# Spectral convolution on one core: frequency mixing by tiles of four rows and half the output channels

## The chip, the core and the metric

The kernel runs on one core of one Trainium2 chip. The core has five engines that run side by side and meet at semaphores: TensorE (PE in the rows; its weight loads have a row of their own, PEld), VectorE (DVE), ScalarE (ACT), GpSimd (POOL) and SyncE (SP). SP and ACT also issue DMA transfers, each into a queue of its own (q1 is SP's, q10 is ACT's); both queues are worked off by the same 16 DMA engines. The metric is the device time of one launch in microseconds (us). Lower is better.

## The reference

The input x is float32 of shape (32, 64, 128, 128): batch, channel, height, width. The kernel computes a group normalisation, a spectral convolution and a residual sum:

```python
# x: (32, 64, 128, 128)
g = x.reshape(32, 32, 2, 128, 128)                     # 32 groups of two channels
x_n = (g - mean(g)) / sqrt(var(g) + 1e-5)
x_freq = rfft2(x_n, norm='ortho')                      # (32, 64, 128, 65)
x_seg = x_freq[:, :, :64, :]                           # 64 row frequencies: 4 heads of 16
w = weights_real + 1j * weights_imag                   # (4 heads, 64 in, 64 out, 16, 65)
out_top = einsum('bihxy,hioxy->bohxy', x_seg, w)       # the mixing: a 64x64 complex product
                                                       # for each of 64*65 frequencies
x_out = irfft2(pad(out_top), norm='ortho')
return x + x_out + bias
```

## The kernel before, in words

The kernel has three stages, with the spectrum in device memory between them.

**Stage 1** takes one batch entry and 16 channels at a time (128 units). SP loads a unit, DVE computes statistics, PE transforms rows (L854) and columns (L867), ACT scales, and SP stores the spectrum `f_spectrum` by groups of eight batch entries (`store_f`, L262).

**Stage 2** is the mixing. It runs over 32 tiles. A tile is two row frequencies kx with all 64 output channels. The names are:

- `w_sb[:, slot]`, two slots in `wring`: the weights of a tile. Partitions 0 to 63 are the real parts by input channel (loaded by SP, L288), partitions 64 to 127 the imaginary parts (loaded by ACT, L800). In device memory one input and output channel has 16 x 65 numbers in a row, so a tile of two kx takes runs of 130 numbers, 520 bytes.
- `planes[:, 0]` and `planes[:, 1]`, in `arena`: the spectrum of four kx each (two tiles), real parts below, imaginary parts above (L314, 4160 KB). `planes[:, 2]` is built from them: DVE negates the imaginary half (L616), ACT copies the real half (L778). Input `[:, s]` and `[:, 2]` side by side give the real and the imaginary result in one matmul of 64 columns (32 batch entries times two).
- `mix_pair`: for each of 5 groups of 13 column frequencies y, PE does 26 matmuls (L922), 13 y times two kx. The stationary operand is `w_sb[:, slot, :, k*KY + y]`, 64 output channels read with a stride of 130 numbers; the results of the two kx go to partitions 0 to 63 and 64 to 127. A float32 matmul stands in the trace as two weight loads and two matmul instructions, so a group has 52 of each.
- The results are copied from PSUM to `g_st` (two buffers), group 0 by DVE (L637), groups 1 to 4 by ACT (L793). DVE also takes the largest weight of the tile in four TENSOR_REDUCE (L595), after its copy of group 0. PE does not begin group 4 until these four are done (`w_seen`), since the buffer of weights is given back with the end of group 4.
- `mix_turn` on SP: it waits for the end of a tile's last group, loads the real weights of the tile after next (L288), after every second tile the planes of four kx (L314), then waits for the copies and stores the tile to `g_spectrum` in two DMAs of 64 partitions (L332).

At the border of stages 1 and 2 SP alone issues the first two tiles' weights, both parts (L288), and the first planes in pieces (`load_first`, L321), with the last stores of the spectrum behind them in the program.

**Stage 3** goes by quads: four output channels, all batch entries. SP loads `g3` from `g_spectrum` (`load_g3`, four DMAs of 128 rows, L396) and x again (`load_x3`, L309); PE does the inverse transform over rows (L947) and, in float16 with a correction term, over columns (L959); ACT and DVE split it (L833, L696), DVE adds x (L707), SP stores (L401). The first `load_g3` waits for the stores of all tiles.

The order of work on each engine is the order in which its block is written; nothing is scheduled by a planner.

## Time and profile before

| | |
|---|---|
| Time, median of 3 runs | 2928.74 us (2926.74 to 2934.28) |
| The profiled execution, its own time | 2933.31 us |
| Its span, first to last instruction | 2931.3 us |
| PE busy in the span | 2416.1 us (82%) |
| PEld busy | 2333.1 us (80%) |
| DVE busy | 1599.6 us (55%) |
| ACT busy | 1095.4 us (37%) |
| Bytes read, written in device memory | 541.53 MB, 270.53 MB |

How to read it: an engine's busy time is an average over three stages with different limits, so the stage has to be picked first, by the time at which lines L922 (the mixing) begins and ends, and then read by itself. "DMA share" is the time that packets took, summed over the 16 DMA engines and divided by 16 times the stretch; packets of one engine overlap somewhat, so that it can go above 1. A row `<- X` names what the engine waited for last.

### The profile page before, as it was taken

How to read it: one execution, taken by the hardware profiler on the slowest of the kernel's cores; microseconds unless marked ns; L12 is line 12 of the kernel's file. 1: busy time of each engine (PE TensorE's matmuls, PEld its weight loads, DVE VectorE, ACT ScalarE, POOL GpSimd, SP SyncE). 2: the span in 40 equal slices, each digit the busy share in tenths (PEclk: the TensorE clock that was granted, in tenths of full speed). 3: DMA queues.
4: the chain of work that ended last, by engine and by line, in shares of the span. 5: the costliest groups of instructions: out<-in, count | busy, mean ns of one | idle time of the engine just before them, and what ended most of it. 6: DMA issues, size and time to landing. Idle time of an engine off the chain costs nothing.

```text
span 2931.3 us, 73915 instructions
## 1 busy us (share of the span) xinstructions
PE 2416.1 (82%) x31616; PEld 2333.1 (80%) x31616; DVE 1599.6 (55%) x2262; ACT 1095.4 (37%) x1122; POOL 305.0 (10%) x1241
## 2 busy tenths in 40 slices
PE   7999999999999917556557556658998898998989
PEld 7999999999999917556457456648997798887978
DVE  5555555555555314544544544446775676766757
ACT  2444444444444404333333333322332232322323
POOL 2323332323332200000000000000000000000000
PEclk9999999999999958777768777769999999999999
DMA  6666776666776799999999999998999999999998
GB/s 198 196 190 195 227 215 199 192 192 194 226 217 196 168 211 266 301 294 329 297 291 317 308 297 312 302 281 315 382 373 341 341 367 352 370 338 340 374 345 304
DMA packets 519827, 817.18 MB, mean 279 GB/s; under 512 B 9184, under 2 KB 271328, under 8 KB 501088
## 3 DMA queue, kind: packets, MB, share of 16 engines
q1 hardware_dynamic: 396128, 748.20, 80.6%
q10 hardware_dynamic: 123360, 63.90, 9.2%
q8 instruction: 281, 4.60, 0.7%
q14 instruction: 58, 0.48, 0.1%
HBM read 541.53 MB, written 270.53 MB: 277 GB/s over the span
## 4 chain that ended last, share of the span: by engine, by line
PE 66%; DMA 15%; SPq 10%; DVE 5%; issue 3%; ACT 0%; POOL 0%; DVEq 0%; ACTq 0%; POOLq 0%
PE ps L947 17%; PE ps L854 16%; PE ps L867 16%; PE ps L959 13%; DMA g_spectrum<-arena 12%; SPq L314 7%; DVE small L595 5%; PE ps L922 3%; DMA wring<-L_conv_weights_imag_dram 1%; PE ps L881 1%; SPq L288 1%; PE ps L883 1%; SPq L332 1%; PE ps L882 1%; DMA f_spectrum<-arena 0%
## 5 line engine op out<-in xcount | busy, mean ns | idle before, releaser
L922 PE MATMUL ps<-arena,wring 128*64 128x64 f32 x8320 | 527.5, 302 | 399.2 <-DVE small L595 208.6
L922 PEld LDWEIGHTS ps<-arena,wring 128*64 128x64 f32 x8320 | 519.9, 221 | 406.8 <-issue 390.5
L947 PE MATMUL ps<-tab,arena 128*64 128x128 f32 x8192 | 520.2, 280 | 88.1 <-issue 59.2
L947 PEld LDWEIGHTS ps<-tab,arena 128*64 128x64 f32 x8192 | 455.3, 140 | 117.7 <-issue 91.7
L833 ACT ACTIVATE arena<-ps,small 128x1024 f16<-128x1024 f32 x256 | 285.0, 1113 | 679.7 <-PE ps L947 679.7
L854 PE MATMUL ps<-tab,wring 128*128 128x128 f32 x4096 | 537.8, 277 | 1.5 <-issue 1.5
L752 ACT ACTIVATE arena<-ps,stat 128x390 f32<-128x390 f32 (+1 forms) x384 | 342.1, 891 | 492.9 <-PE ps L867 492.8
L867 PE MATMUL ps<-tab,arena 128*128 128x130 f32 x4096 | 522.0, 275 | 0.0
L696 DVE SCALAR_TENSOR_TENSOR arena<-ps,small,arena 128x1024 f16<-128x1024 f32 x256 | 328.7, 1284 | 336.8 <-ACT arena L833 336.8
L854 PEld LDWEIGHTS ps<-tab,wring 128*128 128x128 f32 x4096 | 495.2, 193 | 1.7 <-issue 1.7
L867 PEld LDWEIGHTS ps<-tab,arena 128*128 128x128 f32 x4096 | 489.7, 191 | 0.1
L571 DVE COPY arena<-ps 128x512 f32<-128x512 f32 x256 | 177.1, 692 | 468.1 <-PE ps L854 468.1
L959 PE MATMUL ps<-inv_w,arena 128*128 128x128 f16 x6144 | 394.2, 221 | 1.3 <-DVE arena L696 1.1
L959 PEld LDWEIGHTS ps<-inv_w,arena 128*128 128x128 f16 x6144 | 349.9, 99 | 46.4 <-issue 44.7
L793 ACT ACTIVATE arena<-ps 128x832 f32<-128x832 f32 x128 | 210.9, 1689 | 392.6 <-PE ps L922 356.6
L544 DVE BATCH_NORM_STATS2 stat<-wring 128x6 f32<-128x256 f32 x1024 | 351.7, 413 | 10.8 <-DMA wring<-in_x_dram 10.8
L449 POOL TENSOR_TENSOR stat<-stat 128x2 f32<-128x2 f32 (+2 forms) x1152 | 289.2, 267 | 591.4 <-DVE stat L563 339.9
L707 DVE SCALAR_TENSOR_TENSOR wring<-ps,small,wring 128x1024 f32<-128x1024 f32 x256 | 326.7, 1276 | 0.9 <-PE ps L959 0.8
L595 DVE TENSOR_REDUCE small<-wring 128x1 f32<-128x2080 f32 x128 | 287.9, 2312 | 0.9
L616 DVE TENSOR_SCALAR arena<-arena 64x4160 f32<-64x4160 f32 (+1 forms) x33 | 74.4, 2256 | 338.9 <-DMA arena<-f_spectrum 238.0
L778 ACT ACTIVATE arena<-arena 64x4160 f32<-64x4160 f32 (+1 forms) x33 | 117.6, 3566 | 206.5 <-DMA arena<-f_spectrum 177.8
L741 ACT ACTIVATE arena<-ps 128x512 f32<-128x512 f32 x256 | 152.9, 597 | 34.7 <-PE ps L854 34.7
(34 smaller groups left out, 397.5 us busy)
## 6 DMA issues: line engine op xcount, KB each, us to landing
wring<-in_x_dram SPq DMA_DIRECT2D x128, 1024.0 KB, 14.7
out_dram<-wring SPq DMA_DIRECT2D x63, 2048.0 KB, 15.7
wring<-L_conv_weights_real_dram SPq DMA_DIRECT2D x32, 2080.0 KB, 23.8
g_spectrum<-arena SPq DMA_DIRECT2D x64, 1040.0 KB, 20.7
arena<-g_spectrum SPq DMA_DIRECT2D x64, 1040.0 KB, 16.1
f_spectrum<-arena SPq DMA_DIRECT2D x30, 2080.0 KB, 12.8
arena<-f_spectrum SPq DMA_DIRECT2D x15, 4160.0 KB, 34.8
wring<-L_conv_weights_imag_dram ACTq DMA_DIRECT2D x30, 2080.0 KB, 26.2
```

Of the source, the lines that this page charges most:

```text
L449: return nc.gpsimd.tensor_tensor(o, a, b, op)
L544: ins = nc.vector.bn_stats(st[:, s, e, g], x1[j % XR][:, 2 * g:2 * g + 2].rearrange("p c w -> p (c w)"))
L595: nc.vector.tensor_reduce(w_max[:, at:at + 1], piece, mybir.AxisListType.XY, ALU.max, apply_absolute_value=True).then_inc(w_seen, 1)
L696: nc.vector.scalar_tensor_tensor(out=low, in0=ps_v[n % 2].rearrange("p b h o m -> p (b h o m)"), scalar=v_scale, in1=high, op0=ALU.mult, o ...
L707: nc.vector.scalar_tensor_tensor(out=v, in0=ps_o[n % 2].rearrange("p b h w -> p (b h w)"), scalar=v_unscale, in1=v, op0=ALU.mult, op1=ALU. ...
L752: nc.scalar.activation(f_sb[g % 2][:, lo:hi, :, j % BI], ps_f[n][:, 0:(hi - lo) * NC].rearrange("p (q m) -> p q m", m=NC), ACT.Copy, scale ...
L833: nc.scalar.activation(v16[:, n % 2, 0].rearrange("p b h m -> p (b h m)"), ps_v[n % 2].rearrange("p b h o m -> p (b h o m)"), ACT.Copy, sc ...
L854: ins = nc.tensor.matmul(ps_t[n][:, c * P:c * P + P], x1[j % XR][:, 4 * n + c], dft_h, start=True, stop=True)
L867: ins = nc.tensor.matmul(ps_f[n][:, (q - lo) * NC:(q - lo + 1) * NC], t_sb[:, j % TR, r * KQ + q], table, start=(r == 0), stop=(r == 1))
L922: ins = nc.tensor.matmul(ps_g[(m * GPQ + n) % 4][C * k:C * k + C, y], w_sb[:, m % 2, :, k * KY + n * GK + y], planes[:, s::2 - s, 2 * (m % ...
L947: ins = nc.tensor.matmul(ps_v[n % 2][KH * r:KH * r + KH, b, :, o], g3[:, s, o, n * CB + b, r:r + KH], table.rearrange("p (h m) -> p h m", ...
L959: ins = nc.tensor.matmul(ps_o[n % 2][:, b, h], v16[:, n % 2, a, b, h], inv_w16[:, c], start=(t == 0), stop=(t == 2))
```

## The change

- A tile is now four kx and one half of the output channels, instead of two kx and all of them. The number of tiles stays 32. The halves interleave by quads: tile t of a pair has channels 8a + 4t + q, with q from 0 to 3. Both tiles of a pair use the same planes.
- The weights of a tile are read in runs of 260 numbers (1040 bytes), half as many.
- The matmul has 32 stationary columns instead of 64, and the four kx write to the four quarters of the PSUM partitions. There are twice as many matmuls (104 matmul instructions in a group instead of 52).
- `planes[:, 2]` is built once for a pair of tiles, in five pieces, one for each group, behind the copies of the pair's second tile; before, it was built in two halves, each one tile ahead.
- A tile is stored by one DMA of 128 partitions; `g_spectrum` is laid out as (half, kx, channel, part, batch and y). Stage 3 reads a quad's `g3` in eight DMAs of 64 rows, the real parts to even partitions and the imaginary ones to odd partitions.
- The imaginary half of the first weights and of the first planes is issued by ACT, inside and behind its last steps of stage 1.
- The first quad of stage 3 has channels of half 0 alone. Its `load_g3` is issued before the last tile's store, and waits for the stores of half 0.
- The bias comes in 16 small DMAs, as two columns, and is added to two tiles instead of one.

```diff
-    NQ = KX // 2
+    OH = CO // 2
+    WK = 4
+    NQ = KX // WK * 2
...
-        g_dram = nc.dram_tensor("g_spectrum", (KX, 2, CO, B * KY), fp32, kind="Internal").ap()
+        g_dram = nc.dram_tensor("g_spectrum", (2, KX, OH, 2, B * KY), fp32, kind="Internal").ap()
...
-            def load_w(t_head, x0, slot, parts=2):
-                for r, w in enumerate((w_real, w_imag)[:parts]):
-                    src = w.rearrange("h i o x y -> h i o (x y)")[bass.ds(t_head, 1), :, :, bass.ds(x0 * KY, 2 * KY)]
-                    sp.dma_start(w_sb[C * r:C * r + C, slot], src.rearrange("h i o m -> (h i) o m"))\
-                        .then_inc(w_loaded[slot], 16)
+            def load_w(t_head, x0, t, slot):
+
+                src = w_real.rearrange("h i (a t q) x y -> h t i a q (x y)", t=2, q=OQ)
+                src = src[bass.ds(t_head, 1), t, :, :, :, bass.ds(x0 * KY, WK * KY)]
+                sp.dma_start(w_sb[0:C, slot].rearrange("p (a q) m -> p a q m", q=OQ),
+                             src.rearrange("h i a q m -> (h i) a q m")).then_inc(w_loaded[slot], 16)
...
+            def load_g3(t, s):
+
+                for o in range(OQ):
+                    for r in range(2):
+                        src = g_dram[s, :, bass.ds(t * OQ + o, 1), r].rearrange("k o m -> k (o m)")
+                        sp.dma_start(g3[r::2, s, o].rearrange("p b y -> p (b y)"), src).then_inc(g3_loaded[s], 16)
...
-                for k in range(2):
-                    dst = g_dram[bass.ds((i * BODY2 + m) * 2 + k, 1)].rearrange("k r o m -> (k o) r m")
-                    src = g_st[CO * k:CO * k + CO, m % 2].rearrange("p (r b) y -> p r (b y)", r=2)
-                    sp.dma_start(dst, src).then_inc(g_stored[m % 2], 16)
+                dst = g_dram[m % 2, bass.ds((i * 2 + m // 2) * WK, WK)].rearrange("k o r m -> (k o) (r m)")
+                sp.dma_start(dst, g_st[:, m % 2].rearrange("p n y -> p (n y)")).then_inc(g_stored[m % 2], 16)
...
                 elif m == BODY2 - 2:
-
                     load_x3(0, 0)
-                    load_x3(0, 1, 0, UB // 2)
+                    load_x3(0, 1)
                 if m % 2 and not last:
                     load_planes(i + 1, m // 2)
                 store_g(i, m)
+                if last and m == BODY2 - 2:
+                    sp.wait_ge(g_stored[0], 16 * (NQ // 2))
+                    load_g3(0, 0)
...
+            def build(i, s, n):
+
+                if n == 0:
                     dve.wait_ge(pl_loaded[s], (i + 1) * 16 + (0 if s else FIRST_PARTS))
+                wait(dve, mix_done, (i * BODY2 + s * 2 - 1) * GPQ + n + 1)
+                y = slice(n * GK, n * GK + GK)
+                nc.vector.tensor_scalar(planes[0:C, 2, :, :, y].rearrange("p k g y b -> p (k g) (y b)"),
+                                        planes[C:P, s, :, :, y].rearrange("p k g y b -> p (k g) (y b)"),
+                                        -1.0, None, ALU.mult).then_inc(pl_dve, 1)
...
+            def border(j):
+
+                if j == BODY1 - 4:
+                    free_x1(BODY1 - 5)
+                    load_imag(0, 0, 0, 0)
+                    for n in range(2):
+                        act.wait_ge(f_stored[n], 32 * (UNITS // BI - BG) // 2)
+                    load_first(slice(0, FIRST_C), slice(0, BG))
+                elif j == BODY1 - 1:
+                    act.wait_ge(f_stored[0], 32 * UNITS // BI // 2)
+                    act.wait_ge(f_stored[1], 32 * (UNITS // BI // 2 - 1))
+                    load_first(slice(FIRST_C, C), slice(0, BG - 1))
...
+            def mix_tile(i, m):
...
                 for n in range(GPQ):
+                    if m % 2 == 0:
+                        pe.wait_ge(pl_dve, (i * 2 + s) * GPQ + n + 1)
+                        pe.wait_ge(pl_act, (i * 2 + s) * GPQ + n + 1)
...
-                    for y in range(GK):
-                        for k in range(2):
-                            ins = nc.tensor.matmul(ps_g[(m * GPQ + n) % 4][C * k:C * k + C, y],
-                                                   w_sb[:, m % 2, :, k * KY + n * GK + y],
-                                                   planes[:, s::2 - s, 2 * (m % 2) + k, :, n * GK + y, :],
+                    for y in range(n * GK, n * GK + GK):
+                        for k in range(WK):
+                            ins = nc.tensor.matmul(ps_g[(m * GPQ + n) % 4][OH * k:OH * k + OH, y - n * GK],
+                                                   w_sb[:, m % 2, :, k * KY + y],
+                                                   planes[:, s::2 - s, k, :, y, :],
                                                    start=True, stop=True)
                     ins.then_inc(mix_done, 1)
```

SP at the border of stages 1 and 2, before. `wring` holds the weights, `arena` the planes.

```order
L288 DMA wring<-in_L_conv_weights_real_dram 64x64x130 [waits t_done,bn_done]
L288 DMA wring<-in_L_conv_weights_imag_dram 64x64x130
L321 DMA arena<-f_spectrum 16x4x1560 [waits f_stored1,f_stored0]
L321 DMA arena<-f_spectrum 16x4x1560
L262 DMA f_spectrum<-arena 128x2x520 [waits dc_added]
L262 DMA f_spectrum<-arena 128x14x520
L321 DMA arena<-f_spectrum 16x4x520 [waits f_first]
L321 DMA arena<-f_spectrum 16x4x520
L314 DMA arena<-f_spectrum 128x8320 [waits f_stored1]
```

The same place on SP in the changed kernel:

```order
L292 DMA wring<-in_L_conv_weights_real_dram 64x32x260 [waits t_done,bn_done]
L327 DMA arena<-f_spectrum 16x4x1560 [waits f_stored1,f_stored0]
L265 DMA f_spectrum<-arena 128x2x520 [waits dc_added]
L265 DMA f_spectrum<-arena 128x14x520
L327 DMA arena<-f_spectrum 16x4x520 [waits f_first]
L321 DMA arena<-f_spectrum 128x8320 [waits f_stored1]
```

The imaginary weights and one piece of each pair of `load_first` have left SP for ACT's queue, and the weights' shape went from 64 rows of 64 runs of 130 numbers to 64 rows of 32 runs of 260.

SP at the end of the mixing, before, from the loads behind the last tile but one:

```order
L309 DMA wring<-in_x_dram 128x4x512 [waits mix_done]
L309 DMA wring<-in_x_dram 128x4x512 x2
L332 DMA g_spectrum<-arena 64x2x2080 [waits g_act,g_dve]
L332 DMA g_spectrum<-arena 64x2x2080
L332 DMA g_spectrum<-arena 64x2x2080 [waits g_act,g_dve]
L332 DMA g_spectrum<-arena 64x2x2080
L309 DMA wring<-in_x_dram 128x4x512
L396 DMA arena<-g_spectrum 128x2080 [waits g_stored1,g_stored0]
L396 DMA arena<-g_spectrum 128x2080 x3
```

The same place on SP in the changed kernel:

```order
L316 DMA wring<-in_x_dram 128x4x512 [waits mix_done]
L316 DMA wring<-in_x_dram 128x4x512 x3
L343 DMA g_spectrum<-arena 128x4160 [waits g_act,g_dve]
L334 DMA arena<-g_spectrum 64x2080 [waits g_stored0]
L334 DMA arena<-g_spectrum 64x2080 x7
L343 DMA g_spectrum<-arena 128x4160 [waits g_act,g_dve]
L316 DMA wring<-in_x_dram 128x4x512 x4
```

The first load of `g3` now stands between the stores of the last two tiles and waits for one semaphore of the two.

ACT in the mixing, before, two tiles in a row:

```order
L778 ACTIVATE arena<-arena 64x4160 [waits mix_done,pl_loaded1]
L793 ACTIVATE arena<-ps 128x13x64 [waits mix_done,g_stored1]
L793 ACTIVATE arena<-ps 128x13x64 [waits mix_done] x3
L800 DMA wring<-in_L_conv_weights_imag_dram 64x64x130
L778 ACTIVATE arena<-arena 64x4160 [waits mix_done]
L793 ACTIVATE arena<-ps 128x13x64 [waits mix_done,g_stored0]
L793 ACTIVATE arena<-ps 128x13x64 [waits mix_done] x3
L800 DMA wring<-in_L_conv_weights_imag_dram 64x64x130
```

ACT at the same place in the changed kernel:

```order
L812 ACTIVATE arena<-ps 128x13x64 [waits mix_done,g_stored1]
L812 ACTIVATE arena<-ps 128x13x64 [waits mix_done] x3
L763 DMA wring<-in_L_conv_weights_imag_dram 64x32x260
L802 ACTIVATE arena<-arena 64x16x104 [waits mix_done,pl_loaded0]
L802 ACTIVATE arena<-arena 64x16x104 [waits mix_done] x4
L812 ACTIVATE arena<-ps 128x13x64 [waits mix_done,g_stored0]
L812 ACTIVATE arena<-ps 128x13x64 [waits mix_done] x3
L763 DMA wring<-in_L_conv_weights_imag_dram 64x32x260
```

The two long builds, one ahead of each tile's copies, became five short ones behind the copies of every second tile.

## Rows read from the trace of the kernel before

**Rows 1.** Page, part 2: granted clock and DMA share in 40 slices.

```profile
PEclk9999999999999958777768777769999999999999
DMA  6666776666776799999999999998999999999998
```

**Rows 2.** Stretches: length, busy by engine (count), clock, DMA share, GB/s.

```profile
core 0: us, PE busy (x) PEld busy (x) DVE busy (x) ACT busy (x) POOL busy (x), PEclk, DMA share, GB/s
1045.00:1065.00 20.00, 0.00 (x0) 0.00 (x0) 0.00 (x0) 0.00 (x0) 0.00 (x0) 0.50 1.22 176
1094.00:1957.00 863.00, 527.10 (x8318) 519.74 (x8320) 407.03 (x205) 323.07 (x158) 0.37 (x1) 0.76 1.08 302
1986.00:2931.00 945.00, 879.92 (x14336) 805.25 (x14336) 634.40 (x512) 285.02 (x256) 0.00 (x0) 0.96 0.98 349
1960.00:1970.00 10.00, 0.00 (x0) 0.00 (x0) 0.00 (x0) 0.00 (x0) 0.00 (x0) 0.54 0.96 209
...
2000.73:2000.83 0.10, 0.10 (x4) 0.09 (x4) 0.10 (x1) 0.00 (x0) 0.00 (x0) 1.00 1.39 582
```

**Rows 3.** DMA by packets: stretches 1112:1124, 1045:1065 and 1075:1085.

```profile
DMA packets 6455, 3.37 MB, mean 281 GB/s; under 512 B 0, under 2 KB 6454, under 8 KB 6454
...
DMA packets 6780, 3.52 MB, mean 176 GB/s; under 512 B 19, under 2 KB 6780, under 8 KB 6780
...
DMA packets 1788, 3.70 MB, mean 370 GB/s; under 512 B 22, under 2 KB 22, under 8 KB 1788
```

**Rows 4.** Waits in the stretch of the mixing: us, times, longest.

```profile
PE ps L922 <- DVE small L595: 208.6, 31, 14.8
...
PE ps L922 <- DMA wring<-L_conv_weights_imag_dram: 65.2, 8, 21.7
```

**Rows 5.** Order of time, one tile: start and length in us, ..., idle before.

```profile
1378.21 13.05 PE L922 MATMUL ps<-arena,wring 128*64 128x64 f32 x208 [5.71 <-DMA wring<-L_conv_weights_imag_dram]
1393.97 1.64 DVE L637 COPY arena<-ps 128x832 f32<-128x832 f32 x1 [3.05 <-DMA g_spectrum<-arena]
1395.64 9.00 DVE L595 TENSOR_REDUCE small<-wring 128x1 f32<-128x2080 f32 x4
...
1404.79 3.42 PE L922 MATMUL ps<-arena,wring 128*64 128x64 f32 x52 [13.52 <-DVE small L595]
```

**Rows 6.** Lines L922 and L947: duration ns min/median/max.

```profile
L922 PEld LDWEIGHTS ps<-arena,wring x8320: 196/221/247, 1094.0 to 1957.0; 128*64 128x64 f32 x199
...
L947 PEld LDWEIGHTS ps<-tab,arena x8192: 132/137/232, 1986.2 to 2922.2; 128*64 128x64 f32 x200
```

**Rows 7.** Page, part 5: the matmuls of stage 3 over rows, and the builds.

```profile
L947 PE MATMUL ps<-tab,arena 128*64 128x128 f32 x8192 | 520.2, 280 | 88.1 <-issue 59.2
L778 ACT ACTIVATE arena<-arena 64x4160 f32<-64x4160 f32 (+1 forms) x33 | 117.6, 3566 | 206.5 <-DMA arena<-f_spectrum 177.8
```

**Rows 8.** Order of time at the border of stages 1 and 2.

```profile
1026.77 26.38 SPq L288 DMA_DIRECT2D wring<-L_conv_weights_imag_dram  x1
1053.26 12.27 SPq L321 DMA_DIRECT2D arena<-f_spectrum  x2
1065.57 1.05 SPq L262 DMA_DIRECT2D f_spectrum<-arena  x2
1079.01 1.05 SPq L321 DMA_DIRECT2D arena<-f_spectrum  x2
...
1094.06 29.08 PE L922 MATMUL ps<-arena,wring 128*64 128x64 f32 x468 [63.39 <-ACT arena L778]
```

**Rows 9.** Order of time at the end of the mixing.

```profile
1953.92 3.48 PE L922 MATMUL ps<-arena,wring 128*64 128x64 f32 x52 [2.37 <-DVE small L595]
...
1971.09 2.35 SPq L396 DMA_DIRECT2D arena<-g_spectrum  x4
...
1986.25 6.22 PE L947 MATMUL ps<-tab,arena 128*64 128x128 f32 x64 [28.86 <-DMA arena<-g_spectrum]
```

**Rows 10.** DMA between the stages, 1975 to 1985.

```profile
DMA packets 687, 4.21 MB, mean 421 GB/s; under 512 B 64, under 2 KB 64, under 8 KB 220
```

189 lines of the change are left out of this document (88 added, 101 removed).

## The prediction

> **What bounds the kernel now.** I first read the slices of the page [rows 1] to find the stages: the DMA share stands at 9 or more from the moment the mixing begins, and TensorE's clock falls to 5 to 8 tenths there. So in the mixing TensorE is short of work while the DMA engines are not. The table of stretches confirms it [rows 2]: from 1094 to 1957 us PE is busy 527 of 863 us, DVE 407, ACT 323, at a DMA share of 1.08, which is full, since packets of one engine overlap. All 302 GB/s that pass are needed once each: 136 MB of weights, 68 MB of planes, 68 MB of results, 272 MB in all (shapes of the reference; 2080 KB for each of 64 weight transfers, 4160 KB for each of 16 planes, 2080 KB for each of 32 tiles). The packets say why a full DMA moves only 302 GB/s [rows 3]. With weights alone on both queues, 6455 packets of 520 bytes passed in 12 us, 281 GB/s; a store in runs of 2080 bytes over 128 partitions reached 370 GB/s; between the stages loads of long runs reached 421 GB/s [rows 10]. The waits [rows 4] name DVE's reductions as what PE waits for most (208.6 us), but in order of time [rows 5] these began late because a store had to land first (DVE's copy waited 3.05 us for it) or because weights were late. The chain inside a tile is one group 3.4 us, copy 1.64, reductions 9.00, last group 3.42: 17.5 us of the 27.0 us that a tile takes (863 / 32). I conclude that the mixing is bound by DMA, with the tile's own chain some 10 us behind.
>
> **Weights in runs of 1040 bytes.** The price of a packet, for the 16 engines together, is 12 us / 6455 = 1.86 ns at 520 bytes and 10 us / 1788 = 5.59 ns at 2080 [rows 3]. No row has 1040. Bounds: by bytes alone from the longer one, 2.80 ns; no gain at all, twice 1.86 = 3.72. I take the straight line between the two rows, 1.86 + 3.73 / 3 = 3.10 ns, because both have a fixed part in them. The weights then cost 131,072 x 3.10 = 406 us instead of 262,144 x 1.86 = 487: **-81 us** (bounds 0 and -120).
>
> What would speak against this: the Trainium skill, page "DMA: Bandwidth & Descriptors", section Specifications, gives 512 bytes as the smallest transfer for line rate. By that, 520 bytes would be at the rate already and this term would be nothing; the time it gives is the second rival's below. The trace does not agree: 281 GB/s at 520 bytes against 370 at 2080.
>
> **Stores by one DMA of 128 partitions.** Of the stage's 863 us, weights take 487 and planes 68.2 MB / 421 GB/s = 162 [rows 10]; some 12 us at its start had nothing to move, so the stores cost about 200, 6.3 us a tile. A store alone, one half of the partitions at a time, ran at 209 GB/s, in the stretch 1960 to 1970 [rows 2], or 10.2 us a tile; beside weights of the other queue it was cheaper. At the 370 GB/s of a store over 128 partitions they cost 184: **-16 us** (bounds: 0; and -38 at 421 GB/s).
>
> **Plane builds, copies, reductions.** DVE's reductions and both engines' copies keep number and shape. The build on ACT is 3.57 us for 4160 numbers [rows 7], so a piece of 1664 costs some 1.5 us, five of them once for two tiles: the same work, now behind the copies of the pair's second tile. PE then waits at each change of planes for the last copy, the issue of a weight load and the first piece, 1.7 + 0.6 + 1.5 = 3.8 us, 2 us a tile on average, and DVE and ACT, should planes be late, stand with only their builds behind them. I cost it at nothing: a tile now takes (863 - 97) / 32 = 23.9 us by DMA, and its chain is group + 1.64 + 9.00 + group + 2 = 12.6 us and two groups. That cover is 11 us less two groups; without it the 2 us a tile would be 64 us.
>
> **Four quarters.** A group was 52 instructions in 3.42 us, or 62.7 ns each over the long row, 208 in 13.05 [rows 5]. A weight load of 64 columns takes 221 ns here and 137 in stage 3, where the columns lie side by side [rows 6]: what paces the mixing is, as I read it, the strided load of columns. Now there are 104 with half the columns. If each quarter loads while the others do, 104 take 104 / 4 x 62.7 = 1.6 us; if only two overlap, as now, 3.3 us; if nothing is gained from half the columns, 104 x 62.7 = 6.5 us. By the Trainium skill, page "TensorEngine Tiling (Array Packing)", section Key Properties, tiles load and multiply independently, which would give the first; no row here shows four. The sum does not hang on which of the first two holds, since a tile has 23.9 us and five groups of 3.3 us are 16.5. I put this at **0** (bounds 0 and the third rival).
>
> **The border of stages 1 and 2.** SP stood 26.38 us in one issue of imaginary weights, then 12.27 us in the planes' first pieces, so that the last stores of the spectrum, ready at about 1031 (PE stopped 63.39 us before 1094.06), were issued at 1065.57 and PE began 28.5 us later [rows 8]. Without the imaginary parts SP comes to these stores when they are ready, with about 1 MB of real weights ahead in its queue (6 us at 176 GB/s) and the two queues side by side. PE begins at 1031 + 6 + 28.5 - 2 (a shorter first build) = 1064: **-30 us** (bounds -10, where the weights of both queues ahead of the stores cost what they cost now; and -38). That the two halves run better together is read from rows 2 and 3: 176 GB/s on one queue and one half of the partitions, 281 with both. The Trainium skill, same page, section "Issuing engines are not separate DMA queues", says that a second issuing engine saves only issue time; by that I would still have most of the term, since 32 us of issue on SP is what goes. In stage 1 ACT issues three transfers more between its copies, some 2 us, and it is 44% busy by the page: nothing. The 15 further bias DMAs, 0.6 us each on SP, stand ahead of loads that are not needed before PE has done eight units: nothing.
>
> **The border of stages 2 and 3.** PE stood 28.86 us, from the last group's end at 1957.4 to 1986.25 [rows 9], because the loads of `g3` followed all stores. Now the first quad's `g3` goes out behind the store of the last tile but one. From that tile's end DMA has x (4.2 MB), that store (2.1) and `g3` (4.3), 10.6 MB at 349 to 421 GB/s, 25 to 30 us; the last tile takes 15 to 22 us of it. PE waits 5 to 15 us instead: **-18 us** (bounds 0 and -28).
>
> **Stage 3.** Eight DMAs of 64 rows for four of 128, the same runs of 8320 bytes. Four more issues at 2.35 / 4 = 0.59 us [rows 9] are 2.4 us of SP a quad, 35 us over 15 quads, beside a DMA share of 0.98 [rows 2] whose backlog hides them: **+3** (bounds 0 and +35; the rate itself is the first rival).
>
> **Sum.** -81 - 16 - 30 - 18 + 3 = -142 us on the profiled execution's 2933.3: 2791. Its median lies 4.6 us lower, which I take off: **2787 us**, a ratio of 0.952.
>
> **Rivals.**
>
> 1. *`g3` loads at half rate* (ends slower). Transfers of 64 rows have been slow wherever they run alone: 176 and 209 GB/s [rows 2]. If the 68 MB of `g3` go at 209 instead of 421 GB/s, stage 3 is longer by 326 - 162 = 164 us, and with a share of 0.98 nothing hides it: 2787 + 164 = 2951. It ends slower than before below 222 GB/s. Against it: those transfers touched one half of the partitions, these every second one from 0 to 127. Slower by this: 6%; a milder form, +60, 2847: 5%.
> 2. *Runs of 1040 bytes cost what two of 520 do*: 2787 + 81 = 2868. For it: nothing in the rows but that 1040 itself is missing. 8%.
> 3. *PE becomes the bound* (slower). A tile's five groups exceed 23.9 us less 2 from 4.4 us a group, 42 ns an instruction. At 62.7 ns a tile is 32.6 + 2 = 34.6 us, the stage 1107 instead of 766: 2787 + 341 = 3128. For it: the count of instructions doubles, and in stage 3, too, each costs 520.2 us / 8192 = 63.5 ns [rows 7], as if 63 ns were a price for any instruction. Against it: where a group of L947 begins, four weight loads and four matmuls start within 0.10 us [rows 2], and L947 streams twice the columns. 5%.
> 4. *One slot's loop binds*: after a pair's second tile come weights 12.7, planes 10.1 and a store 5.8 us in one queue before DVE may copy, then copy, reductions and a last group, 1.6 + 9.0 + 2 to 3: 42 to 43 us for a pair against 47.9 by DMA. Backlog from the tile before adds to it; 5 us a pair would make 16 x 5 = 80: 2867. 12%.
>
> **Chances and range.** The forecast and its own range, 2735 to 2835, have 64%; the rivals as given. My range is 2710 to 2880: it takes in the lower bounds of the weights and the stores partly, and rivals 2, 4 and the mild form of 1. Faster by over 0.3% (about what a measurement of this kernel can tell from no change): 0.86; within it 0.03; slower 0.11.
>
> **What would show it.** Right: the mixing lasts 740 to 790 us at a DMA share still above 1 and 340 to 365 GB/s; packets fall by some 131,000; SP no longer stands 26 us in an issue and PE begins near 1064; the idle of PE ahead of L947's like is 5 to 15 us; stage 3 stays near 945 us. The forecast is wrong if the DMA share in the mixing falls below 0.95 (then a chain binds), if a group takes over 4 us, or if stage 3 goes above 980.

## The result and the profile after

The changed kernel takes 2897.31 us, the median of 4 runs (2896.14 to 2898.4), beside 2929.18 us for the kernel before on the same chip: a ratio of 0.9897, 95% interval 0.9869 to 0.9925. It is faster by 1%, and not by the 5% I forecast; 2897 lies outside my range of 2710 to 2880. The execution that was profiled took 2896.14 us, with a span of 2894.2.

The page of the changed kernel, part 2 (the span in 40 slices; PE is TensorE, PEclk its granted clock, DMA the busy share of the DMA engines):

```profile
span 2894.2 us, 90920 instructions
...
PE   7999999999999934545554454456999999999999
...
PEclk9999999999999966656576666657999999999999
DMA  7666777666677698989999998989999999999998
```

Beside [rows 1]: in the mixing (slices 15 to 27) the DMA row now has 8s among its 9s, where it was full, and the clock stands at 5 to 7 where 7s and 8s were the rule. Whatever the mixing waits for, it is no longer DMA alone. The program has also grown: 90,920 instructions in all, of which 16,640 are the mixing's matmuls and as many their weight loads.

The same stretches as in [rows 2], for the changed kernel: the mixing, stage 3 over rows up to its last matmul there, and two short pieces of the mixing that I come to below (the columns are those of [rows 2]):

```profile
1082.00:1970.00 888.00, 448.75 (x16640) 417.53 (x16640) 409.58 (x254) 336.93 (x207) 0.38 (x1) 0.64 0.90 297
1983.00:2885.00 902.00, 867.19 (x14282) 796.24 (x14284) 629.24 (x509) 284.13 (x255) 0.00 (x0) 0.98 1.01 365
...
1094.00:1104.00 10.00, 6.66 (x382) 6.25 (x383) 1.68 (x1) 3.46 (x3) 0.00 (x0) 1.00 0.39 76
1500.00:1515.00 15.00, 6.96 (x252) 6.72 (x254) 11.70 (x8) 4.38 (x3) 0.00 (x0) 0.59 1.08 346
```

The mixing got longer, 888 us for 863, though its weights come in half as many packets. The whole difference by stage, from the spans of the two executions (2931.3 and 2894.2):

| | before | after | difference | forecast |
|---|---|---|---|---|
| mixing begins at | 1094.1 | 1082.3 | -12 | -30 |
| mixing | 863 | 888 | +25 | -97 |
| stand between mixing and stage 3 | 28.9 | 13.3 | -16 | -18 |
| stage 3, to the end | 945 | 911 | -34 | +3 |
| sum | | | -37 | -142 |

One row of four is right. Two brought less than I forecast, the mixing with the other sign, and one, stage 3, brought more by something that is in no term of my sum.

TensorE's waits over the whole span, changed kernel (what waited, what it waited for: us in total, times, longest; L936 are the mixing's matmuls, L961 stage 3's over rows, L802 the plane builds on ScalarE):

```profile
PE ps L936 <- issue: 364.9, 118, 5.6
PE ps L936 <- ACT arena L802: 91.3, 16, 37.4
PE ps L961 <- issue: 33.7, 6, 6.5
...
PE ps L936 <- DMA wring<-L_conv_weights_imag_dram: 19.8, 6, 7.4
PE ps L961 <- DMA arena<-g_spectrum: 13.3, 1, 13.3
```

Read beside [rows 4], this is the whole story of the mixing. What TensorE waited for most before, DVE's reductions with 208.6 us, is gone from the list, and the weights fell from 65.2 to 19.8. In their place stand 364.9 us in 118 stands for "issue", that is, for nothing that a semaphore explains: the engine's own instructions were not there. The account closes: 449 us busy, 365 for issue, 54 for builds (91.3 less the 37.4 ahead of the first tile) and 20 for weights are 888 us.

The kernel before had waits for issue too, 34.5 us for L922 and 59.2 for L947, but not of this kind. All nine of L922's stand where TensorE's loop of the mixing jumps back to its head, about every 110 us, or 50 matmuls behind that place. One such place before, and the stretch behind it:

```profile
1414.91 3.42 PE L922 MATMUL ps<-arena,wring 128*64 128x64 f32 x50 [6.70 <-issue]
1420.74 9.96 PE L922 MATMUL ps<-arena,wring 128*64 128x64 f32 x158 [2.42 <-issue]
1432.06 16.25 PE L922 MATMUL ps<-arena,wring 128*64 128x64 f32 x260 [1.36 <-DVE small L595]
```

The last row is 520 instructions in 16.25 us, 8.0 us for each 256, without a stand, in a stretch (1300 to 1500) with a DMA share of 1.10.

What a stand of the changed kernel looks like, in order of time: four bursts of the mixing, the first two with little DMA traffic and the last two with much (start, length, matmuls, and in brackets the idle time before and its cause):

```profile
1094.21 2.20 PE L936 MATMUL ps<-arena,wring 128*32 128x64 f32 x127 [1.39 <-issue]
1097.68 2.23 PE L936 MATMUL ps<-arena,wring 128*32 128x64 f32 x127 [1.27 <-issue]
...
1504.41 3.65 PE L936 MATMUL ps<-arena,wring 128*32 128x64 f32 x128 [4.71 <-issue]
1511.68 3.64 PE L936 MATMUL ps<-arena,wring 128*32 128x64 f32 x127 [3.63 <-issue]
```

Each burst has 127 or 128 matmuls with as many weight loads, 256 instructions in full (a few records can be missing from a trace); then nothing, wherever in a group of 104 that falls. The DMA view says what is between them. The share of the queues in 1.3 us, from 1501.7 to 1503, in the stand ahead of the third burst:

```profile
DMA packets 429, 0.46 MB, mean 355 GB/s; under 512 B 0, under 2 KB 428, under 8 KB 428
...
q8 instruction: 1, 0.02, 5.4%
```

One packet of kind "instruction" crosses in that window, on the same DMA engines as 428 packets of weights, and the burst follows 1.4 us behind the window's end. In the burst itself (1504.41 to 1508.05) none crosses; in the stand behind it (1508.1 to 1511.6) there is one again. The same rows over 1100 to 1950 us, first of the kernel before:

```profile
q1 hardware_dynamic: 135539, 190.86, 75.9%
q10 hardware_dynamic: 123360, 63.90, 31.8%
q8 instruction: 75, 1.23, 0.6%
```

and of the changed kernel:

```profile
q1 hardware_dynamic: 68269, 187.46, 63.9%
q10 hardware_dynamic: 61920, 63.90, 26.1%
q8 instruction: 133, 2.18, 1.1%
```

133 instruction packets in place of 75, of 2.18 MB / 133 = 16.4 KB each: beside bursts of 256 instructions, 64 bytes for each. By their count, a piece of 256 instructions (of any engine) was consumed in 11.3 us before and is in 6.4 us now. The shares also give an estimate of what one packet takes on its DMA engine: 5.4% of 16 x 1.3 us is 1.1 us here, and in the nearly idle stretch from 1094 to 1104 two packets are 1.3% of 16 x 10 us, 1.0 us each. So the packet itself is hardly slower beside full queues; what grows is the wait for its turn. The Trainium skill describes this in "Runtime: NRT & Kernel Launch", section "Instruction fetch mechanics": instructions are refilled by DMA in blocks of 16 KiB, 256 instructions. By that, the trace agrees. The same section of the Trainium skill says that the fetch is hidden, because instructions are dispatched more slowly than they are filled; here the trace does not agree: 364.9 us of the mixing are stands for it.

### The profile page after: what moved, and what is told of

The parts are those of the page before. It is cut to its first block, busy times and chain, and to the rows that moved or that the text cites. A ratio compares the mean times of both kernels' runs of the same rounds, so it can differ in the third digit from the quotient of the medians.

```text
span 2894.2 us, 90920 instructions
## 1 busy us (share of the span) xinstructions
PE 2329.6 (80%) x39936; PEld 2225.8 (77%) x39936; DVE 1600.4 (55%) x2310; ACT 1107.1 (38%) x1169; POOL 306.6 (11%) x1241
## 4 chain that ended last, share of the span: by engine, by line
PE 76%; issue 11%; DMA 9%; ACT 1%; SPq 1%; ACTq 1%; DVE 1%; POOL 0%; DVEq 0%; POOLq 0%
PE ps L961 17%; PE ps L869 16%; PE ps L882 16%; PE ps L973 13%; PE ps L936 12%; DMA wring<-L_conv_weights_imag_dram 7%; PE ps L896 1%; PE ps L898 1%; DMA f_spectrum<-arena 1%; ACTq L770 1%; DMA g_spectrum<-arena 1%; ACT arena L802 1%; PE ps L897 1%; DMA arena<-f_spectrum 0%; DMA wring<-in_x_dram 0%
## 5 line engine op out<-in xcount | busy, mean ns | idle before, releaser
L936 PE MATMUL ps<-arena,wring 128*32 128x64 f32 x16640 | 448.8, 296 | 476.4 <-issue 364.9
L936 PEld LDWEIGHTS ps<-arena,wring 128*32 128x32 f32 x16640 | 417.5, 168 | 507.6 <-issue 499.4
L961 PE MATMUL ps<-tab,arena 128*64 128x128 f32 x8192 | 515.3, 280 | 47.0 <-issue 33.7
L961 PEld LDWEIGHTS ps<-tab,arena 128*64 128x64 f32 x8192 | 453.1, 139 | 74.0 <-issue 48.3
L812 ACT ACTIVATE arena<-ps 128x832 f32<-128x832 f32 x128 | 219.8, 1719 | 550.8 <-PE ps L936 550.8
L631 DVE COPY arena<-ps 128x832 f32<-128x832 f32 x32 | 54.0, 1689 | 379.8 <-PE ps L936 326.5
L616 DVE TENSOR_SCALAR arena<-arena 64x1664 f32<-64x1664 f32 x80 | 79.3, 1022 | 121.5 <-PE ps L936 90.4
```

The costliest lines, as they stand in the source:

```text
L936: ins = nc.tensor.matmul(ps_g[(m * GPQ + n) % 4][OH * k:OH * k + OH, y - n * GK], w_sb[:, m % 2, :, k * KY + y], planes[:, s::2 - s, k, :, ...
L961: ins = nc.tensor.matmul(ps_v[n % 2][KH * r:KH * r + KH, b, :, o], g3[:, s, o, n * CB + b, r:r + KH], table.rearrange("p (h m) -> p h m", ...
```

## The experiments

In the diffs, `-` is the kernel that is named as the base. Times of the kernel before are those measured beside each. The kernels with 32-column matmuls alone, with half the matmuls, and the two with light transfers were measured by one execution each.

### The mixing: 32-column matmuls alone

Base: the kernel before. Its 64-column matmuls become two of 32 columns; weights, stores, builds and borders stay.

```diff
-for k in range(2):
-    matmul(ps_g[...][C * k:C * k + C, y], w_sb[:, m % 2, :, ...], ...)
+for q in range(4):
+    k, o = q // 2, 32 * (q % 2)
+    matmul(ps_g[...][C * k + o:C * k + o + 32, y], w_sb[:, m % 2, o:o + 32, ...], ...)
```

> The kernel before, with each mixing matmul of 64 columns written as two of 32, on neighbouring quarters; nothing else differs, weights still in runs of 520 bytes. Theory (instructions): the doubled count alone takes the mixing from 863 to 880 to 930 us. Rival (DMA bound, the count is free): 863 stays. Rival (PE pays 62.7 ns an instruction): above 1050.

It took 2982.59 us against 2932.84: slower by 50 us. The mixing of this kernel by the table of stretches, and its waits:

```profile
1093.00:2034.00 941.00, 448.75 (x16640) 417.75 (x16640) 407.35 (x205) 332.45 (x158) 0.37 (x1) 0.63 1.01 278
```

```profile
PE ps L923 <- issue: 477.5, 138, 8.0
...
PE ps L923 <- DMA wring<-L_conv_weights_imag_dram: 10.6, 1, 10.6
```

The mixing is 78 us longer, a little beyond what I had expected, and the waits for DVE and most of those for weights have turned into waits for issue, 477.5 us. TensorE is busy for less time than before (449 for 527 us): the matmuls themselves are not slower, their number is the price. So four quarters alone lose 78 us in this stage, and the rest of the change took back 53 of them. The total grew by 50 us only, since stage 3 over rows took 909 us here for 936: its waits for issue are 30.7 us in 6 stands, for 59.2 in 12, which is the matter of placement shown further down.

### The mixing: half the matmuls

Base: the changed kernel. Behind the first four tiles only two of each four quarters are computed; the other half of the mixing is left out.

```diff
-for k in range(WK):
+for k in range(WK if isinstance(i, int) else WK // 2):
```

> The changed kernel with half of the mixing matmuls left out behind the first four tiles (kx 0 and 1 of each tile alone), all transfers kept. Theory (instructions): with 65 chunks of instructions instead of 130 the mixing is bound by DMA again and lasts 740 to 790 us, as the prediction's sum had it (763), and the whole 2770 to 2800. Rival (the packets of 1040 bytes or the stores bring nothing): it lasts 850 or more.

Its mixing by the table of stretches, and its waits:

```profile
1083.70:1872.70 789.00, 370.46 (x9360) 354.69 (x9360) 406.73 (x254) 326.53 (x206) 0.38 (x1) 0.69 0.97 333
```

```profile
PE ps L936 <- DVE small L599: 181.0, 28, 16.5
PE ps L936 <- issue: 99.3, 38, 4.8
```

Mixing 789 us, at the upper end of the window that I had given in the prediction (740 to 790) for a mixing that DMA binds, at a share of 0.97 and 333 GB/s; the reductions are waited for again, as in [rows 4]. With half the instructions, most of the change's savings of DMA time do arrive (-74 us against the 863 of before; my terms for weights and stores were -97). It is not a clean case of a stage bound by DMA: 99 us of waits for issue are left, and 49 us for builds behind the first. Its total, 2846.33 us, missed what I had expected by 46 us. That is stage 3, which over rows took 946 us where the changed kernel's took 902, for a reason of placement shown further down.

### The mixing: light weights, and light weights with light planes

Base: the changed kernel. Behind the first transfers, an eighth of each weight transfer; the rest of the weights is left out. In the second kernel also only a quarter of each transfer of planes.

```diff
-load_w / load_imag: src (all 8 channel rows of a quarter) -> w_sb
+load_w / load_imag: src[..., 0:1, ...] -> w_sb[..., 0:1]
```

> The changed kernel, in which each weight transfer behind the first two tiles brings one eighth of the channels; the products are then of stale weights. Theory (instructions): PE in the mixing stands because its next 256 instructions (16 KB, one packet of the queue marked 'instruction') come late behind data in the DMA engines. With less data in the way the gaps after each 126 to 128 pairs fall from 3 to 5 us to about 1.4, which is what they are where DMA is nearly idle (1094 to 1104 us), and the mixing from 888 to some 550 to 650 us. Rival (PE itself: four quarters drain the array or the queue every 128 pairs): the gaps stay at 3 to 5 us and the mixing above 800. Rival (DMA bandwidth alone): the mixing falls too, but the gaps keep their length.

> The changed kernel with an eighth of each weight transfer and a quarter of each plane transfer behind the first ones (the rest is left out), all instructions as before. Tells whether the stand of TensorE after each 128 pairs depends on what else the DMA engines carry: 1.3 to 1.4 us with idle DMA, about 2.2 at 213 GB/s, 3.1 at 297 GB/s. By that theory at 110 to 150 GB/s it is 1.5 to 2 us, mixing 560 to 660 us. Rival (a fixed price of TensorE's): the stand stays near 2.2 us, the mixing at 690 to 710.

Both mixings, the first with light weights, the second with light planes too:

```profile
1080.30:1792.30 712.00, 388.03 (x16640) 362.19 (x16640) 407.30 (x254) 337.76 (x206) 0.38 (x1) 0.75 0.58 213
```

```profile
1080.70:1747.20 666.50, 366.70 (x16640) 343.56 (x16640) 406.97 (x254) 337.78 (x206) 0.38 (x1) 0.80 0.47 161
```

and their first row of waits, in the same order:

```profile
PE ps L936 <- issue: 266.2, 119, 6.2
```

```profile
PE ps L937 <- issue: 236.5, 116, 7.9
```

With the DMA engines busy for 0.58 and 0.47 of the time the stage is 176 and 221 us shorter, so what else they carry does matter. But I had put the stand at 1.4 us for the first and 1.5 to 2 for the second, and it is 2.2 us in the mean and then 2.0 (266.2 / 119, 236.5 / 116), where it was 3.1 in the changed kernel. Both mixings missed their windows at the upper end or beyond it (712 for 550 to 650, 666 for 560 to 660). The order of time of the second kernel shows why the mean is a poor measure:

```profile
1414.11 3.64 PE L937 MATMUL ps<-arena,wring 128*32 128x64 f32 x126 [5.39 <-issue]
1419.62 5.87 PE L937 MATMUL ps<-arena,wring 128*32 128x64 f32 x253 [1.87 <-issue]
```

5.39 us in one stand, and 1.87 in the next, behind which two pieces even ran without one. The DMA view tells the two apart. In the first stand (1408.73 to 1414.11) 339 GB/s pass on the queue of stores and planes, and one instruction packet among them; in the second (1417.75 to 1419.62) and in the one of 1.77 us behind the double burst nothing passes, 0 GB/s. In the double burst (1419.62 to 1425.5) two instruction packets cross while TensorE works. So there is a part that no idle queue takes away, 1.3 to 1.9 us at the end of most pieces of 256 instructions, and a part that the traffic of that moment adds. Neither theory as I had put it, all of it traffic or a fixed 2.2 us, holds alone. The other rival, that the four quarters drain the array every 128 pairs, would give a stand behind every piece; the 253 pairs without one speak against it. Why the next piece is mostly not there ahead of need even beside idle queues stays open.

### The results' layout and the stores alone

Base: the kernel before. Real and imaginary part side by side, one store of 128 partitions for each tile, eight loads of 64 partitions for each quad.

```diff
-g_dram (KX, 2, CO, B * KY);  2 stores of 64 partitions, runs of 8320 bytes
+g_dram (KX, CO, 2, B * KY)
+dst = g_dram[ds((i * BODY2 + m) * 2, 2)].rearrange("k o r m -> (k o) (r m)")
+sp.dma_start(dst, g_st[:, m % 2].rearrange("p n y -> p (n y)"))
+load_g3: for o: for r: g3[r::2, s, o] <- g_dram[:, ds(i * OQ + o, 1), r]
```

> The kernel before with only the results' layout of the changed one: real and imaginary part of a channel side by side in DRAM, one store of 128 partitions and runs of 16640 bytes for each tile, eight loads of 64 partitions for each quad of g3. Tiles, weights in 520-byte runs and 64-column matmuls stay. My prediction's term was -16 us (bounds 0 and -38) in the mixing, +3 in stage 3: total 2916. From the packets of the changed kernel (632 ns for 16640 bytes against 2 x 395) the DMA time saved is 3968 x 158 / 16 = 39 us, so the mixing may fall to 825-850: total 2890-2916. Rival (loads of 64 partitions at half rate): stage 3 above 980 us.

It took 2893.48 us, ratio 0.9868 (0.984 to 0.9896). Alone it gives as much as the whole change. Mixing, stage 3 over rows, and two of its waits:

```profile
1096.40:1923.20 826.80, 530.06 (x8320) 520.87 (x8320) 407.42 (x205) 327.43 (x158) 0.38 (x1) 0.78 1.04 315
1946.40:2882.30 935.90, 876.17 (x14287) 801.93 (x14288) 629.98 (x509) 284.14 (x255) 0.00 (x0) 0.96 0.99 350
```

```profile
PE ps L920 <- DMA wring<-L_conv_weights_imag_dram: 191.3, 20, 18.0
```

The whole lies at the lower end of the 2890 to 2916 that I had expected. The mixing lost 36 us, and stage 3 lasts what it did before (936 and 936): eight loads of 64 partitions for four of 128 cost nothing, so my first rival falls, and the 34 us that stage 3 gained in the changed kernel are not from the layout. The weights are what is late now; the stage is still DMA's.

### Stage 3: the place of a loop

Base: the kernel before, and the changed kernel. Ahead of stage 3 stand matmuls of one column that nobody reads; they shift where TensorE's loop over two quads begins in its stream of instructions, and do nothing else.

```diff
+for _ in range(20):    # kernel before; in the changed kernel range(44)
+    matmul(ps[:, 7, 0:1], ident, ones_col)
```

Each call makes two matmuls and two weight loads: by the pages, 40 matmuls were added to the kernel before and 88 to the changed one, so 80 and 176 instructions (88 is what my expectation said by mistake; the loop stands where it was meant to stand).

> The kernel before, with 20 matmuls of one column (80 instructions) ahead of stage 3, at a place where PE stands idle; this shifts the start of PE's loop of stage 3 from place 173 to place 253 of its 256 instructions, where the changed kernel has it at 254. Theory (placement): in the kernel before PE stands twice at each of the six ends of that loop, 6.3 us and, 25 matmul pairs later, 3.2 to 4.6 us; the second goes, stage 3 falls from 945 to 911 us, and the whole to about 2895, ratio 0.988. Rival (the eight loads of g3 or the layout made stage 3 faster): no change, ratio 1.000.

> The changed kernel with 44 idle one-column matmuls (88 instructions) on TensorE in front of stage 3, so that the stage's loop of two quads begins at the same place of TensorE's stream, modulo 256 instructions, as in the kernel before. Placement theory (a jump back to a place late in its piece of 256 instructions costs one stall, to a place in the middle two): the second stall of 3 to 5 us comes back after each of 6 jumps, stage 3 goes from 911 to 940-946 us, total 2920 to 2932. Rival (stage 3 gained from the layout of the results in DRAM, whose loads have 16640-byte strides now): stage 3 stays at 911, total 2897.

Kernel before with padding: 2899.87 us, ratio 0.9914 (0.988 to 0.9948). Changed kernel with padding: 2934.11 us, ratio to before 1.0011 (0.9993 to 1.0029). Idle instructions gave the one 33 us, and took from the other all that the change had gained; 2895 and 2920 to 2932 had been expected. Stage 3 over rows went from 936 to 905 us in the first and from 902 to 927 in the second (in the second TensorE also stands some 20 us between mixing and stage 3 for 13). The waits of L947's like, first the kernel before, from the same view of its trace:

```profile
PE ps L947 <- issue: 59.2, 12, 7.6
```

before with padding, the changed kernel with padding:

```profile
PE ps L949 <- issue: 34.8, 6, 7.4
```

```profile
PE ps L963 <- issue: 53.0, 12, 6.3
```

Six or twelve stands, for six jumps back. In order of time, at one jump, before and then before with padding:

```profile
2329.69 3.03 PE L947 MATMUL ps<-tab,arena 128*64 128x128 f32 x25 [6.28 <-issue]
2336.46 1.12 PE L947 MATMUL ps<-tab,arena 128*64 128x128 f32 x7 [3.74 <-issue]
```

```profile
2315.23 3.68 PE L949 MATMUL ps<-tab,arena 128*64 128x128 f32 x32 [6.25 <-issue]
```

The stand of some 6 us at the jump is in both. The second, 25 matmuls (50 instructions) further on, is in one. That fits a jump target some 50 instructions ahead of the end of its piece of 256: those that are left run out before the next piece has come. (My expectation had counted 83, from place 173 to 256.) In the kernel with half the matmuls the loop begins 32 instructions earlier, modulo 256, than in the changed kernel (4 tiles x 65 y x 2 matmuls x 4 instructions = 2080 fewer), and there the six stands were 12.6 us each:

```profile
PE ps L961 <- issue: 75.8, 6, 13.3
```

If the expectation's count of places is off by the 33 that the trace suggests, this head is the last instruction of its piece, and 12.6 us would be two fetches of 6.3 us in a row. That is a reading; that the place of the head decides is shown, the rule behind it is not.

So what the changed kernel gained in stage 3 it gained by luck: other instructions ahead of the loop moved its head. The page of the Trainium skill named above, "Runtime: NRT & Kernel Launch", same section, says that a taken branch out of the current window forces a fetch before execution goes on. By that, the trace agrees with the stand at each jump, 33.7 / 6 = 5.6 us in the mean.

### Stage 3: the loop written out

Base: the kernel before, and the changed kernel.

```diff
-with pe.Fori(1, PAIR3) as t:
+for t in range(1, PAIR3):
     for s in range(2):
         inverse_body(t, s)
```

> The kernel before with TensorE's loop of stage 3 written out, so that there is no jump back; the same work otherwise. If the jump itself costs the stalls, all 12 stands <-issue of L947's like (59.2 us) go, and stage 3 is shorter by 40 to 60 us unless DMA (372 GB/s already beside them) takes over: total 2870 to 2892. Rival (the stalls belong to DMA or to buffers of that moment): they stay, 2929.

> The changed kernel with TensorE's loop of stage 3 written out. The six stands <-issue (33.7 us) go; by the kernel before, where 59 us of them went and 40 us came back as waits for DVE behind DMA, stage 3 gains 5 to 10 us: total 2885 to 2893. Rival (the loop's stands were all that stage 3 lost): 34 us, total 2863. If it is 2885 to 2893, both kernels' stage 3 has its floor by DMA near 905 to 910 us.

The kernel before gained: 2912.0 us, ratio 0.9929 (0.9907 to 0.9952). All its stands for issue in stage 3 over rows are gone, and this has come:

```profile
PE ps L959 <- DVE arena L696: 39.7, 17, 4.2
```

59 us went and 40 came, a net of 20. I had expected 2870 to 2892 and missed it: what I had only named as a condition, that DMA takes over, is what happened, and stage 3 then ran at 359 GB/s and a share of 1.01. The changed kernel did not gain: 2898.17 us, ratio 0.9886 (0.9864 to 0.9908), where it has 0.9897 with its loop. Its stage 3 over rows came to 897 for 902 us, its mixing to 895 for 888, and 2885 to 2893 had been expected, so this one missed too. At a share of 1.01 and 365 GB/s there was little left to win.

### The border of stages 1 and 2

Base: the changed kernel, and the kernel before. First planes and the spectrum's last stores go ahead of the second tile's weights; ScalarE issues no planes until one unit before the end of stage 1.

```diff
 border(j == BODY1 - 4): load_imag(0, 0, 0, 0)
-                        load_first(slice(0, FIRST_C), slice(0, BG))
+border(j == BODY1 - 1): load_first(slice(0, FIRST_C), slice(0, BG))
 SyncE and ScalarE, behind stage 1:
-load second tile's weights; load_first; store_f; load_first
+load_first; store_f; load_first; load second tile's weights
```

> The changed kernel with the transfers of the border in another order: ScalarE issues its first planes one unit before the end of stage 1 and the rest behind its last copy, ahead of the second tile's imaginary weights; SyncE issues the last store of the spectrum and the last first planes ahead of the second tile's real weights. Theory (what ScalarE stood in an issue for 17 us, and SyncE 10 us in the same way, is why the border gave 12 us and not 30): TensorE has no stand of 12 us in stage 1, the mixing begins at 1055 to 1065, total 2872 to 2880. Rival (the border is bound by the rate of its transfers, whatever their order): the mixing begins near 1075 to 1082, total 2890 to 2897.

> The kernel before with only its first loads on two queues (imaginary halves issued by ScalarE) in the order that let ScalarE go on: first planes one unit before the end of stage 1 and behind it, the second tile's weights last. My prediction's term was -30 us (bounds -10 and -38): the mixing begins at 1064 to 1070 instead of 1094, total about 2902 if it is kept to the end. Rival (seen in the changed kernel: 14 us earlier at the start of the mixing, 11 longer in it): the mixing is bound by DMA from its first tile and what is late now are the second tile's weights, total 2915 to 2925.

What had to be mended: the queues' issues in the changed kernel, in order of time, beside [rows 8], first two of ScalarE, then TensorE's stand behind them, then one of SyncE:

```profile
1006.20 0.72 ACTq L763 DMA_DIRECT2D wring<-L_conv_weights_imag_dram  x1
1007.02 17.25 ACTq L770 DMA_DIRECT2D arena<-f_spectrum  x1
...
1025.11 3.48 PE L869 MATMUL ps<-tab,wring 128*128 128x128 f32 x16 [11.84 <-ACT arena L735]
...
1041.12 10.29 SPq L327 DMA_DIRECT2D arena<-f_spectrum  x1
```

ScalarE stood 17.25 us in one issue, right behind the issue of 2080 KB of weights, and with it its copies, for which TensorE stood 11.84 us. SyncE stood 10.29 us in the same way. In the changed kernel with the new order TensorE's stand of 12 us is gone, and the mixing begins at 1068.5, 14 us earlier and 26 us ahead of the kernel before, close to the -30 I had forecast. But I had expected the mixing to begin at 1055 to 1065 and a total of 2872 to 2880, and the total did not move: 2901.76 us, ratio 0.9901 (0.9872 to 0.993), where the change itself has 0.9897. Its mixing is 11 us longer (899), its stage 3 six. Its mixing by the table of stretches, its waits for issue, and its first bursts in order of time:

```profile
1068.50:1967.30 898.80, 447.38 (x16640) 416.78 (x16640) 409.38 (x254) 336.76 (x206) 0.38 (x1) 0.65 0.90 296
```

```profile
PE ps L936 <- issue: 379.7, 121, 5.5
```

```profile
1077.10 3.64 PE L936 MATMUL ps<-arena,wring 128*32 128x64 f32 x127 [3.68 <-issue]
```

15 us more of stands for issue, which covers the 11. The changed kernel's bursts at 1094 and 1097 stood 1.39 and 1.27 us beside nearly idle queues; here one of the first stands 3.68. The second tile's weights are beside it: from 1068.5 to 1073.4 ScalarE's queue moves 640 packets of its weights, at 327 GB/s in all. That they are what slows these bursts was not tried by itself.

On the kernel before, the same border gave 2916.06 us, ratio 0.9927 (0.9899 to 0.9955), inside the window of the rival of my expectation (2915 to 2925). The mixing begins 19 us earlier (1075) and ends 10 us earlier (1947): of the 30 us that I had put down, 10 reach the end of the mixing in this trace. The execution that was profiled is the slowest of seven (2926.81 us), so by the median it may be more.

### What gained, together

Base: the kernel before, with its tiles and its 64-column matmuls: the results' layout, the border in the better order, and TensorE's loop written out.

> What gained, on the tiles of the kernel before (64-column matmuls, weights in 520-byte runs): results side by side in DRAM with one store of 128 partitions for each tile (-38 measured alone), first loads on two queues, and TensorE's loop of stage 3 written out (-20 alone). If they add up and the border keeps 10 to 25 us: 2850 to 2865. Rival (DMA bounds mixing and stage 3, so what one gives the other takes back): 2880.

It took 2848.81 us (2845.01 to 2855.03, 4 runs), ratio 0.9714 (0.9692 to 0.9735), just under the 2850 to 2865 that I had expected, and beats both kernels. Its mixing and its stage 3 over rows:

```profile
1072.60:1904.80 832.20, 530.24 (x8320) 521.15 (x8320) 407.37 (x205) 326.48 (x158) 0.38 (x1) 0.79 1.05 317
1927.70:2844.30 916.60, 874.40 (x14288) 802.16 (x14288) 628.65 (x509) 284.13 (x255) 0.00 (x0) 0.98 1.01 357
```

By medians the parts had given 38, 20 and 20 us alone, and together give 88, within what the intervals of the three allow. By the two ratios it is 1.8% faster than the changed kernel, on the old tiles.

## Why the prediction was wrong, point by point

- **Four quarters, put at 0.** This is the step that failed. Its reading of the array was right: 127 matmuls in 2.20 us are 17 ns each at a granted clock of 1.00, where a matmul with its load had cost 62.7 ns [rows 5], and 62.1 in the 468 of [rows 8], at a granted clock of 0.95, so the quarters do load and multiply side by side, and a group of 104 is 1.8 us of work, near the 1.6 that I gave. What failed is that I priced the group by the array only. Busy and issue time, 449 + 365 us over 160 groups, are 5.1 us a group, 49 ns for each matmul. I had named the point from which it decides (4.4 us) and "if a group takes over 4 us", and gave the case 5%, since I looked for a price of each instruction in the array and the rows spoke against one. The price was ahead of the array, in how instructions come. The rows of before did not hold this price: their waits for issue, 34.5 and 59.2 us, belong to the jumps of two loops, and doubling the instructions between two jumps would not have doubled them. What they did hold is the pace, 256 instructions in 8.0 us, and 75 instruction packets beside full queues; that four quarters would call for such a packet every 2.2 us is what I did not ask. The granted clock made it worse: in the burst at 1504.41 the clock is 0.50, the lower level (1.2 GHz), and 128 matmuls take 3.65 us in place of 2.20; around it lie stands of 3.6 to 4.7 us.
- **Plane builds, put at 0 with the cover named.** The builds cost TensorE 54 us behind the first (91.3 - 37.4), 3.6 us at each of 15 changes of planes, as I had sized them (3.8). Without their cover I had them at 64 us. The cover was DMA being late, and with the instructions as the bound DMA was no longer late. With 5.1 us a group and these 64 us the mixing comes to 160 x 5.1 + 64 = 880, the sum to 2933.3 + 17 - 30 - 18 + 3 - 4.6 = 2901, beside the measured 2897. With the measured 5.1 us a group these two steps carry the error; the other misses nearly cancel.
- **Weights in runs of 1040 bytes, -81.** Right in DMA time. The imaginary halves are the only thing on queue q10 from 1100 to 1950: 31.8% of 16 engines for 63.9 MB before, 26.1% after, 5.7% of 850 us = 48 us, and, as an estimate, as much for the real halves: 97 us, within the bounds of 0 and -120. My second rival, no gain, falls. By the rule that I quoted from the Trainium skill, page "DMA: Bandwidth & Descriptors", section Specifications, that 512 bytes have line rate, it would have been nothing; the measurement decides against it. What it is worth in time no run shows alone: with half the matmuls the mixing was 74 us shorter than before, of which the stores by themselves give 36, so some 38 are left for the weights, half of the term. To the changed kernel it was worth next to nothing, because the stage was no longer bound by DMA: a share of 0.90, under the 0.95 that I gave as the mark of a chain.
- **Stores by one DMA, -16.** Too small: 36 us in the mixing and 38 in all when done alone. I took a rate of 370 GB/s for it from one stretch, and bounded it at -38; alone it lay at the bound.
- **The border of stages 1 and 2, -30.** -12 in the changed kernel. I had costed three transfers on ScalarE at "some 2 us: nothing"; one of them alone took 17.25. I had SyncE's stand of 26.38 us in front of me [rows 8] and read it as a property of SyncE's list; the changed kernel shows ScalarE paying it too, behind its own weights. (The section that I quoted there on a second issuing engine stands in the Trainium skill's page "DMA: Bandwidth & Descriptors", and not in the page on tiling that was named last before it.)
- **The border of stages 2 and 3, -18.** Right: 28.86 to 13.31 us, and the stand lay in the 5 to 15 us that I gave.
- **Stage 3, +3.** The layout did cost nothing. The -34 is the place of the loop, of which the prediction said nothing.
- **The rivals.** 1 and 2 fell. 4 did not come to decide; its terms add up to 41 to 42 us, and not to 42 to 43. 3, TensorE as the bound, is what happened, with the price I gave for it too high: 49 ns and not 62.7, which over 16,640 matmuls is 228 of the 231 us between its 3128 and the result.

## What to carry to other kernels

Count instructions as bytes, and ask how long 256 of them last. Here 8.0 us for a piece went without a stand beside full DMA queues, and pieces of 2.2 to 3.65 us had one of 3.1 us in the mean. Look in order of time at where an "issue" wait stands before scaling it: one at a loop's jump does not grow with the instructions between the jumps. Price a term that is hidden twice, with and without its cover, and carry the second into the range where another term of the same sum takes the cover away. And before a gain is laid to an edit, shift the program by some idle instructions: here 80 of them were worth 1%.

## What the runs showed of the hardware that I had not expected

- TensorE's instructions come in packets of 16.4 KB over the same 16 DMA engines as the data; the stand at the end of a piece was 1.3 to 1.4 us in a stretch of 76 GB/s and 3.6 to 4.7 us in one of 346 GB/s. The packet itself takes 1.0 to 1.1 us in both, as an estimate from the shares.
- A jump back in TensorE's program costs 5.6 us in the mean beside full queues; by the place of its target a second stand of (59.2 - 34.8) / 6 = 4.1 us follows, or the one is 12.6 us long. Written out, the loop has none.
- Four 32-column matmuls run side by side: 17 ns each at a granted clock of 1.00, where two of 64 columns gave 62 to 63 ns each, at 0.95 as at 0.78.
- An issue behind 2080 KB of weights in runs of 520 or 1040 bytes held its engine for 10 to 26 us, ScalarE as well as SyncE.
- The store in runs of 16640 bytes over 128 partitions saved the mixing 36 us of 863 against two of 8320 over 64.
